# Mamba loop of a two-stage model: ScalarE's silu block two decays later, the x projection and the turn of B one unit later

## What was changed

ScalarE's block of both `silu_xi` calls, `silu_z` and the table load behind it stands behind decay 2 of a step where it stood behind decay 0. TensorE's x projection stands behind the inputs of units 2 and 3 (before: 1 and 2), its turn of B behind that of unit 5 (before: 4). ScalarE's copies of the two results stand behind decays 4 and 6 (before: 3 and 5). No operation is added or left out.

```diff
@@ TensorE, step(l, b), v counts the units
                             if more(l, n):
-                                if v in (1, 2):
-                                    x_proj(l, n, v - 1)
-                                if v == 4:
+                                if v in (2, 3):
+                                    x_proj(l, n, v - 2)
+                                if v == 5:
                                     turn_b(l, n)
                                 if v in (5, 6):
                                     dt_proj(l, n, v - 5)
@@ ScalarE, step(l, b), w counts the decays
                             decay(l, b, w)
-                            if w == 0 and not first(l, b):
+                            if w == 2 and not first(l, b):
                                 if more(l, n):
                                     silu_xi(l, n)
                                 silu_z(l, b)
...
                             if more(l, n):
-                                if w == 3:
+                                if w == 4:
                                     copy_dbc(l, n)
-                                if w == 5:
+                                if w == 6:
                                     copy_bt(l, n)
```

## The program it belongs to

```python
def _selective_scan(u, delta, A, Bm, Cm, D):
    def step(h, inp):
        u_t, d_t, b_t, c_t = inp
        dA = jnp.exp(d_t[:, :, None] * A)
        h = dA * h + (d_t * u_t)[:, :, None] * b_t[:, None, :]
        y = jnp.einsum('bds,bs->bd', h, c_t)
        return (h, y)
    ...
    return ys.transpose(1, 0, 2) + u * D

def _mamba_layer(x, in_w, cw, cb, xp_w, dtw, dtb, A_log, D, ow):
    xz = jnp.einsum('bld,ed->ble', x, in_w)
    xi, z = jnp.split(xz, 2, axis=-1)
    xc = jax.lax.conv_general_dilated(xi.transpose(0, 2, 1), cw[:, None, :], ...)
    xc = jax.nn.silu(xc.transpose(0, 2, 1) + cb)
    dbc = jnp.einsum('bld,ed->ble', xc, xp_w)
    dt, Bm, Cm = jnp.split(dbc, [DT_RANK, DT_RANK + D_STATE], axis=-1)
    delta = jax.nn.softplus(jnp.einsum('blr,dr->bld', dt, dtw) + dtb)
    A = -jnp.exp(A_log)
    y = _selective_scan(xc, delta, A, Bm, Cm, D)
    y = y * jax.nn.silu(z)
    return jnp.einsum('bld,od->blo', y, ow)
```

## Where the time went without the edit

| | before |
|---|---|
| median time | 1486.25 us |
| profiled execution | 1489.08 us |
| its span in the profile | 1487.3 us |
| TensorE busy (matmul) | 1244.8 us, 84% |
| VectorE busy | 1139.9 us, 77% |
| ScalarE busy | 1045.7 us, 70% |
| GpSimd busy | 968.5 us, 65% |
| scans (L2200) | 512, 591.9 us busy, 44.7 us idle ahead of them, of it 20.4 behind decays |
| weighing of two main units (L1778) | 192, 2368 ns each |
| same scan of two steps in a row | starts at 1117.77 and 1167.49 us: 49.72 us a step |

### Its profile

One profiled execution on the slowest core, in us unless ns is written; L12 is line 12 of the kernel. 1 busy time (PEld: TensorE's weight loads), 2 busy tenths in 40 slices (PEclk: granted clock), 3 DMA queues, 4 the chain that ended last, 5 costly groups with the idle time before them and its releaser, 6 DMA issues. The chain is left out here.

```text
span 1487.3 us, 21373 instructions
## 1 busy us (share of the span) xinstructions
PE 1244.8 (84%) x6427; PEld 618.8 (42%) x6427; DVE 1139.9 (77%) x1603; ACT 1045.7 (70%) x1804; POOL 968.5 (65%) x920
## 2 busy tenths in 40 slices
PE   6367899999349989876999999989998998999874
PEld 4351344444334666433444444444443444344331
DVE  7847887778765222278999999999999999999985
ACT  4328988889252223275898888888988888988871
POOL 7632311111664600387889988998899889989993
PEclk9777999999759999898999999999999999999998
DMA  2121333333134114223143414341433243314301
GB/s 61 40 88 64 106 111 93 92 93 91 48 117 173 33 35 120 72 66 86 31 115 88 101 40 107 85 107 46 106 89 92 56 110 87 89 47 107 87 8 57
DMA packets 84333, 120.62 MB, mean 81 GB/s; under 512 B 17410, under 2 KB 43256, under 8 KB 83848
## 3 DMA queue, kind: packets, MB, share of 16 engines
q1 hardware_dynamic: 77416, 100.99, 25.9%
q0 software_dynamic: 6816, 18.42, 4.3%
HBM read 96.15 MB, written 24.77 MB: 81 GB/s over the span
## 5 line engine op out<-in xcount | busy, mean ns | idle before, releaser
L2200 DVE TENSOR_TENSOR_SCAN hs<-decay,dbx 128x512 f32<-128x512 f32 x512 | 591.9, 1205 | 44.7 <-ACT decay L2082 20.4
L1778 POOL TENSOR_TENSOR hcm<-hs,Cc 128x1024 f32<-128x1024 f32 x192 | 453.0, 2368 | 24.6 <-DVE hs L2200 16.7
L2082 ACT ACTIVATE decay<-dtr,a_cur 128x512 f32<-128x512 f32 x512 | 350.7, 710 | 3.6 <-DVE hs L2200 3.3
L1902 PEld LDWEIGHTS dbx<-ident_sb,scaled 128*128 128x128 f32 x1536 | 178.2, 143 | 284.2 <-issue 127.2
L1902 PE MATMUL dbx<-ident_sb,scaled 128*128 128x128 f32 x1536 | 244.8, 283 | 52.9 <-POOL scaled L1761 27.3
L2060 ACT ACTIVATE scaled<-duT,BT 128x256 f32<-128x256 f32 x506 | 224.5, 495 | 27.4 <-PE dbx L1902 26.8
L1771 POOL TENSOR_TENSOR hck<-hs,Cc 128x512 f32<-128x512 f32 x128 | 163.5, 1277 | 54.5 <-DVE hs L2200 50.6
L1899 PE MATMUL dbx<-du,spread_sb 128*128 128x512 f32 x256 | 146.1, 654 | 13.0 <-DVE hs L2200 13.0
L894 ACT ACTIVATE ex<-tt 128x1024 f32<-128x1024 f32 x128 | 138.1, 1079 | 4.5 <-DVE tt L944 3.6
L1829 PE MATMUL slots<-XT,w_tap 128*128 128x512 f32 (+1 forms) x240 | 124.3, 606 | 3.8 <-PEq L1274 3.8
L1761 POOL TENSOR_SCALAR scaled<-duT,BT 128x256 f32<-128x256 f32 x256 | 118.3, 480 | 0.0
(11 more groups left out here) (335 smaller groups left out, 2050.1 us busy)
## 6 DMA issues: line engine op xcount, KB each, us to landing
dtr<-dt_turn SPq DMA_DIRECT2D x60, 512.0 KB, 7.8
Cc<-bc_turn SPq DMA_DIRECT2D x256, 64.0 KB, 2.2
dt_turn<-dt SPq DMA_DIRECT2D x15, 512.0 KB, 2.9
Bb<-bc_turn SPq DMA_DIRECT2D x64, 64.0 KB, 2.0
conv_row<-in_conv_row SPq DMA_DIRECT2D x4, 512.0 KB, 5.7
w_rg<-in_w_rg SPq DMA_DIRECT2D x8, 256.0 KB, 2.9
w_ru<-in_w_ru SPq DMA_DIRECT2D x8, 256.0 KB, 3.1
w_rd<-in_w_rd SPq DMA_DIRECT2D x8, 256.0 KB, 3.8
```

What stands on the lines that cost most here:

```text
L1778: nc.gpsimd.tensor_tensor(hcm[:, (m - 1) % MR:m % MR + 1, :], hs[:, q % HR:p % HR + 1:p - q, :], Cc[:, k:k + 1, :].broadcast_to([P, 2, 512 ...
L1902: last = nc.tensor.transpose(dbx[bank_of[p]][:, P * kk:P * kk + P], scaled[:, (b + k) % 2, kk, g, :, :].rearrange("p j c -> p (j c)"), ide ...
L2082: nc.scalar.activation(dec[:, p % DR, :], dtr[:, b % 2, g, :], ACT.Exp, scale=a_cur[:, 4 * g + k:4 * g + k + 1]).then_inc(s_dec, 1)
L2200: nc.vector.tensor_tensor_scan(hs[:, p % HR, :], dec[:, p % DR, :], dbx[bank_of[p]][:, :], 0.0, ALU.mult, ALU.add).then_inc(s_sc, 1)
```

## Measured

About level: a run takes 0.38% more time than it did.

The changed kernel takes 1492.91 us (median of 14 runs, 1490.37 to 1496.19) against 1486.35 us before (median of 14 runs, 1483.75 to 1490.64). The medians lie 6.56 us apart. The ratio, which is worked out from the single runs and not from the two medians, is 1.0038, with a 95% interval from 1.0029 to 1.0048. The profiled execution took 1492.7 us and has a span of 1490.9 us; busy times hardly moved (TensorE 1241.7 us, VectorE 1143.1, ScalarE 1044.3, GpSimd 970.3).

A forecast was written before the change was run, and what follows sets the result against it. VectorE's scans pace the loop, but scan 10 waits for GpSimd behind TensorE's fold, so the 0.5 us or so won earlier is lost. A slide of 14 x 0.68, 9.5 us, gave 1495.5 us, range 1485 to 1501.

The forecast's parts named there:

- slower by over 0.5%: Whole kernel: the outcome given chance 0.62, against 0.28 for within 0.5% and 0.10 for faster by over 0.5%.
- The removed stop: VectorE at the step boundary: scan 1's 0.89 us wait for its decay goes, but only lengthens the stop at scan 10.
- the stop at scan 10: VectorE at unit 10: scan waits 0.40 us for GpSimd; the 0.5 us or so won by scans 1 to 3 lengthens it.
- z slides by 0.6 to 0.75 us: TensorE ahead of unit 0's input: z needs both silus of xc, 1.24 us later, so starts 0.6 to 0.75 us later.
- The prediction's strongest rival: TensorE, z to fold: hidden slack absorbs the slide, half of 0.89 us won in 15 steps, near 1479.5 us; no separate chance.
- GpSimd waits for the fold: GpSimd's first direct product: its 2.04 us stop, which the profile gives to a scan, is by the code for the fold.
- the change only reorders what lies between: TensorE from z to the fold: no idle time, only reordering, so the fold slides as much as z, 0.6 to 0.75 us.
- the full 0.68 us: Slide per step reaching scan 10, taken for 14 steps (first has no block, last no next xc): 9.5 us.

## Looking back

### Why the prediction was right, and where its sum was off

The forecast was 1495.5 us, 9.25 us above the 1486.25 us of before, in a range from 1485 to 1501. Measured were 1492.91 us, 5.6 us more by the ratio. Direction and mechanism were right and the size was not. The range also held a kernel without any change in time, and the likeliest outcome by the stated chances, slower by over 0.5% at 0.62, did not come: 0.4% lies within the 0.5% that had 0.28.

- **What made the kernel slower.** The main cause is a handover between engines that the change made late. ScalarE's silu of xc ends two decays later in each step, and TensorE's z waits for it. The whole of TensorE's list behind z slides, up to the fold that frees a buffer of GpSimd's direct products, and the scan of unit 10 (scan 10), from which a step is counted here, waits for GpSimd. With only the silu block moved the kernel took 1495.09 us against 1486.12, a step of 50.45 us against 49.75. With the change kept and only the input of unit 0 put ahead of z, so that TensorE has work while it waits, it took 1485.05 us, and the fold was back at its old place in the step to 0.01 us.
- **The removed stop is real and wins nothing, but it went elsewhere than predicted.** The prediction said that the 0.89 us for which scan 1 stood behind a decay would vanish, and that this would only lengthen the stop at scan 10. It vanished: the scans' wait for decays fell from 20.4 to 6.5 us in the loop. But the stop at scan 10 grew only from 0.40 to 0.58 us, and with the block alone moved it stayed at 0.40. Most of the time went into stops for TensorE ahead of scan 1 (0.36 us) and of the multiplication for unit 7 (0.59 us). That the removal by itself wins nothing was shown by the block one decay later than before: no stop at scan 1, z later by only 0.04 us, and a step of 49.59 us against 49.49.
- **z slides by 0.6 to 0.75 us.** Counted from one scan 10 to the next, the silu starts 1.22 us later (29.79 against 28.57) and z 0.64 us later (31.20 against 30.56). The difference, 0.58 us, is the lag that TensorE had before: it was busy until 0.73 us behind the silu, and needs 0.14 us to start behind it now. A run with the block behind decay 1 slid z by only 0.04 us, one with it behind decay 3 by 1.24 us.
- **TensorE has no hidden slack.** The prediction's strongest rival was that TensorE could absorb the slide between z and the fold. With the block one decay later than in the change, z, the fold and the next scan 10 each came 0.60 us later in the step.
- **GpSimd waits for the fold, whatever the profile's row says.** The row named a scan for a stop of 2.04 us; the code and a start 0.17 us behind the fold spoke for the fold. With two more buffers, so that this one wait fell away, the product started 1.66 us ahead of the fold, the stop at scan 10 was gone, and the kernel took 1474.77 us, 0.8% less than before the change, though TensorE's wait ahead of z was 0.90 us long. No run gave the two buffers to the kernel before the change, so what they are worth there stays open.
- **The term that was mis-sized: "the change only reorders what lies between".** The prediction took the stretch from z to the fold as equally long in both orders, and so let the full 0.68 us pass into each of 14 steps. The new order is itself shorter. With the x projection and the turn of B moved alone a step took 49.49 us against 49.75, and z to the fold 13.03 us against 13.30, since two inputs of units that follow each other take 1.03 us where apart they took 1.18, and a second such pair takes 1.02 us where it took 1.13. In the changed kernel that stretch took 13.11 us, and 0.64 us of slide less 0.19 is 0.45. So a usual step grew by 0.43 to 0.50 us and not by 0.68.
- **Two smaller terms were left out.** At the three changes of layer ScalarE first copies the layer's constants, which the lag of TensorE had covered. There TensorE waits 0.88 us ahead of z instead of 0.48, and the step grew by about 0.88 us (from scan 10 at 832.30 us to scan 10 at 882.91 us it is 50.61, against 49.73 before). And the end got shorter: from scan 10 of the 15th step to the last gating of y it took 83.93 us against 86.13. In that last stretch the stop of 1.41 us for a decay is gone, and z need not wait for a next xc, so that the later block costs nothing there. This gain belongs to the block: with the block alone moved the stretch took 83.95 us, with the x projection and the turn of B alone 86.14.
- **The sum.** The 13 steps from the second step's scan 10 to the 15th's took 653.86 us against 646.56, which is +7.30. From the first scan of the loop to the first of these scans 10 it was +0.23 (81.06 against 80.83), at the end -2.20. That makes +5.33 us, and the ratio of 1.0038 is 5.6 us. The two profiled spans differ by 3.6 us only, because the part ahead of the loop, which both kernels have in common, was 3.13 us shorter in the changed kernel's profile and the part behind the last gating 1.40 us longer; in the eight profiles the loop's first scan starts anywhere from 648.88 to 653.98 us. That the forecast of 9.25 us comes close to the 8.97 us of the block alone is in part luck, since it left out both the three longer steps and the shorter end.
- **ScalarE's longer wait for the x projection costs nothing that the runs show.** It is the wait that grew the most (26.8 us against 4.1). With the x projection and the turn of B moved alone it was 9.4 us, and the kernel took 1482.91 us. With the block behind decay 1 it was 19.5 us at 1483.33 us, and with two more buffers 28.4 us at 1474.77 us: all three are faster than before the change.

The Trainium skill bears on the size of one step of the block's move. Its page "ScalarE: Activation LUTs", in the section "What ACT_TABLE_LOAD costs", says that activations back to back overlap by about 93 ns. This case's trace agrees: a decay lasts 0.71 us, and each further one in a row adds 0.61 to 0.62 us. The third decay ahead of the block cost 0.60 us a step.

### What to carry to other kernels

A stop that is plain on the bottleneck engine is worth removing only if what the later stops of the same round wait for comes earlier too. Here a later stop of only 0.40 us was enough to make the removal of 0.89 us worthless, because its end was set by a chain on other engines. Follow the round until it closes, and see which stops would grow in its place. When a block of one engine is moved later, look for the engine that waits for its results and ask how long that engine was busy past them: up to that lag the move is free, beyond it each 0.6 us goes through in full, and what helps is to put work that does not need the result ahead of the waiting instruction. And do not trust a wait's label alone: GpSimd's was named after the scans, but ended 0.17 us behind a fold in every kernel with four buffers, and taking away the wait for the fold took it away.

### What the runs showed of the hardware that was not expected

- Order alone changes TensorE's time: four transposes of 128x128 that directly follow four others take 1.03 us for all eight, but 0.59 us for each four where a matmul with a 40-column weight stands between. The weight loader's rows of the changed kernel show a difference:

```profile
1115.82 0.14 PEld L1902 LDWEIGHTS dbx<-ident_sb,scaled 128*128 128x128 f32 x1 [0.24 <-issue]
...
1117.77 0.86 PEld L1902 LDWEIGHTS dbx<-ident_sb,scaled 128*128 128x128 f32 x8 [0.84 <-DVE hs L2200]
1118.79 0.15 PEld L1849 LDWEIGHTS slots<-xc,w_xp 128*40 128x40 f32 x2 [0.17 <-issue]
1119.78 0.30 PEld L1899 LDWEIGHTS dbx<-du,spread_sb 128*128 128x128 f32 x2 [0.83 <-issue]
```

  The matmuls of these four rows start at 1116.24, 1117.77, 1118.80 and 1119.78 us. The first load, behind z with its 128-column weight, starts 0.42 us ahead of its matmul. The second stands behind a fold with a 32-column weight, the third is the 40-column load itself, and the fourth stands behind it; these three start together with their matmuls. What in the weight path makes this so was not tested.
- One buffer wait was worth more than the change it was meant to explain: cutting it took 1.3 us off each step, 0.57 us at scan 10 itself. Two later stops of 0.24 and 0.44 us went with it; how GpSimd's lateness had fed them was not traced.
